# A perceiver block on one core: 22 of the 28 leading max steps are moved beside the second batch's K and V projections

## The chip, the core and the metric

The kernel runs on one core of a Trainium2 chip. The metric is the device time of one execution in microseconds, here the median of three runs. The profile is of one further execution by the hardware profiler. A core has TensorE (PE; its weight loads are shown as PEld), VectorE (DVE), ScalarE (ACT), GpSimd (POOL) and SyncE (SP). Each engine takes its own instructions strictly as they stand in its program, and waits on semaphores that other engines and DMA transfers raise. In this kernel every DMA is issued by SyncE. TensorE's products are written into PSUM, which has eight banks of 128 x 512 fp32.

## The reference, cut to what matters

```python
N, L, E, H = (4, 512, 256, 16)
D = E // H
q = _proj(query, wq); k = _proj(key, wk); v = _proj(value, wv)     # query 2x256x256, key and value 2x4096x256
scores = jnp.einsum('nhqd,nhkd->nhqk', q, k) / D ** 0.5
scores = jnp.where(mask, scores, -jnp.inf)
out = jnp.einsum('nhqk,nhkd->nhqd', jax.nn.softmax(scores, axis=-1), v)
...
x = x + _L0_xattn_ref(_layernorm(x), ctx_1024, ctx_1024, ..., mask)
x = x + _L0_attn_ref(_layernorm(x), ...)
x = x + _L0_ffn_ref(_layernorm(x), ...)
```

It is a cross attention of 256 queries over 4096 keys in 2 batches and 16 heads, then a small self attention within groups of 16 rows, then a feed-forward part with 8 experts. Only the first of the three is touched by the change.

## The kernel before, in words

**Projections.** The context (2 batches x 4096 rows x 256) is taken in 16 chunks of 512 rows, chunks 0 to 7 for the first batch and 8 to 15 for the second. For a chunk c SyncE loads `ctx_raw` (two buffers), ScalarE copies it rounded to `ctx_high` (`high_chunk`), VectorE takes the rest as `ctx_low` (`low_chunk`), and TensorE makes each product of high and low parts by three matmuls. K goes in two halves e = 0, 1 of 128 output rows, six matmuls of 512 columns each; V in two halves v = 0, 1 of twelve matmuls of 256 columns each. ScalarE copies a finished K half from PSUM to `kp` (high part), VectorE writes the low part, and SyncE stores both parts to `k_parts` in DRAM. VectorE copies the V halves from PSUM to `V`. In the first batch ScalarE and VectorE also turn a slice of the mask per chunk into `mask_int`, `mask_turned` and `mask_bias`. V has four PSUM banks, so that two chunks alternate; K has one bank for each half. The walk over the chunks is a hardware loop written once for all engines (`all_chunks`): chunks 0 to 7, the transposes of x, chunks 8 and 9, the query projection, chunks 10 to 13, SyncE's first loads of queries and keys (`load_first`), chunks 14 and 15.

**Attention.** The 32 heads (2 batches x 16) are 16 pairs. A pair is worked in 16 steps; a step is one unit of 512 keys of one head for all 256 queries in the score part, or 1024 keys for 128 queries in the max part. Altogether there are 256 steps. For each step a

- the max part (`scores_for_max(a, c)`, c = 0, 1, L1001) multiplies queries by keys into `ps_a` (two buffers), and VectorE reduces it with the mask to row maxima (`maxima`, L792). After the 16 steps of a pair `negate_max` makes `neg_max`, GpSimd splits it (`split_max`, L475, L477), TensorE turns it into rows (`turn_max`, L1019), and ScalarE copies these beside the queries (`copy_rows`, L594).
- the score part (L1029 for the mask, L1042 for the product), LEAD_A - LEAD_B = 23 steps later, gives scores with the maximum already taken off; ScalarE exponentiates (L585), GpSimd masks every second unit (L469), and five steps later TensorE multiplies by V (`values`, L1057).

TensorE's order is `step(s)` for s from -LEAD_A = -28 to 255: step s holds the max part of s + 28, the score part of s + 5 and the values of s. So 22 steps, s = -28 to -7, hold a max part alone; at s = -6 `turn_max(0)` comes first, and from s = -5 the score part runs too. The max part of step a waits in `a_max` for the maximum of step a - 2, because `ps_a` has two buffers.

**Keys and queries** are read back from DRAM: `load_keys(half)` brings 2048 keys of a pair by six DMAs of 16 rows x 8 KB, `load_queries(pair)` brings a pair's queries by six DMAs of 16 KB. A half serves eight steps. There are five key buffers: `kst_first`, which has memory of its own, and four in `kst_late`, which lie on the memory of the projection's buffers and so can be filled only when these are done. In each key buffer GpSimd sets two groups of two rows to one (L462, two memsets for each buffer). GpSimd does the memsets of the four late buffers one after another, and `split_max(0)` stands behind them.

## Time and profile before

| | us |
|---|---|
| median of 3 runs | 734.28 |
| lowest, highest | 732.39, 739.56 |
| the profiled execution's own time | 733.12 |
| its span | 731.3 |
| busy PE, DVE, ACT, POOL | 680.6, 501.7, 417.7, 397.3 |
| projections (first to last matmul) | 7.7 to 105.6 |
| first max step to first `turn_max` | 114.0 to 144.4 |

The span is the time from the first to the last recorded instruction; the profiled execution's own time is 1.8 us longer, and lies 1.2 us under the median. A matmul's recorded duration is longer than what it adds in a row of matmuls, so the distance between starts is what counts. The granted clock is given as a share of full speed: 1.00 is 2.4 GHz and 0.50 is 1.2 GHz.

### The profile page before, as it was taken

The numbers are of one execution on the slowest core, as the hardware profiler recorded it, in microseconds if no ns is written. First come the engines' busy times: TensorE is split into PE (matmuls) and PEld (weight loads), VectorE is DVE, ScalarE is ACT, GpSimd is POOL, SyncE is SP. The second block draws the span as 40 slices with busy tenths as digits, with TensorE's granted clock in tenths as the row PEclk, the third lists the DMA queues.
The fourth block names the chain that finished last, engine by engine and source line by source line (L and its number), as shares of the span: only waits on it lengthen the run. The fifth ranks groups of instructions, "written<-read, shape, count | busy, mean of one in ns | idle before, by whom it ended". The sixth has DMA issues, their size and how long they took to land.

```text
span 731.3 us, 14850 instructions
## 1 busy us (share of the span) xinstructions
PE 680.6 (93%) x5836; PEld 448.2 (61%) x5836; DVE 501.7 (69%) x835; ACT 417.7 (57%) x754; POOL 397.3 (54%) x232
## 2 busy tenths in 40 slices
PE   5999975899999999999999999999969599999997
PEld 4998972355555555555555555555545478888887
DVE  5887655968888888888888888886032665555543
ACT  3554320058777777777777877778733344444431
POOL 5000005358788878888788878787832423333310
PEclk9999995559999999999999999999989699999999
DMA  8886959813445453635386854510002202222000
GB/s 299 300 290 242 305 139 197 105 28 61 76 62 85 57 88 50 93 51 92 60 157 134 130 89 66 78 16 2 1 1 87 86 0 87 87 86 86 0 0 30
DMA packets 29790, 71.38 MB, mean 98 GB/s; under 512 B 6433, under 2 KB 14114, under 8 KB 25506
## 3 DMA queue, kind: packets, MB, share of 16 engines
q1 hardware_dynamic: 29730, 70.55, 42.6%
q8 instruction: 41, 0.67, 0.4%
q14 instruction: 19, 0.16, 0.1%
HBM read 52.18 MB, written 18.35 MB: 96 GB/s over the span
## 4 chain that ended last, share of the span: by engine, by line
PE 76%; issue 9%; DVE 5%; ACT 3%; POOL 3%; SPq 2%; DMA 2%; ACTq 0%; POOLq 0%; DVEq 0%
PE ps_v L1057 19%; PE ring L1042 16%; PE ps_a L1001 9%; PE ring L1029 6%; PE ps_a L939 4%; PE ps_a L940 4%; PE ps_a L941 4%; PE ring L939 2%; PE ring L941 2%; PE ring L940 2%; PE ring L1067 2%; ACT up_high L631 2%; SPq L355 1%; DVE V L902 1%; DVE xn L792 1%
## 5 line engine op out<-in xcount | busy, mean ns | idle before, releaser
L792 DVE CUSTOM_DVE_ANT_0 xn<-ps_a,mask_bias 128x1024 bf16<-128x1024 f32 x256 | 312.4, 1225 | 73.3 <-PE ps_a L1001 70.1
L469 POOL TENSOR_TENSOR probs<-probs,mask_int 128x1024 int32<-128x1024 int32 x128 | 301.5, 2377 | 77.4 <-ACT probs L585 76.4
L585 ACT ACTIVATE probs<-ring 128x512 f32<-128x512 f32 x512 | 276.3, 596 | 73.5 <-PE ring L1042 60.3
L1057 PE MATMUL ps_v<-probs,V 128*17 128x256 f32 x2048 | 160.8, 388 | 1.1 <-POOL probs L469 1.1
L1001 PE MATMUL ps_a<-kst_late,qst 50*128 50x512 f32 x400 | 156.5, 477 | 5.2 <-DMA kst_late<-k_parts 2.8
L1042 PE MATMUL ring<-qst,kst_late 50*128 50x256 f32 x800 | 148.2, 305 | 0.0
L1042 PEld LDWEIGHTS ring<-qst,kst_late 50*128 50x128 f32 x800 | 107.0, 185 | 63.7 <-ACT probs L585 35.3
L1001 PEld LDWEIGHTS ps_a<-kst_late,qst 50*128 50x128 f32 x400 | 64.1, 199 | 14.7 <-DVE unit_max L792 9.8
L939 PE MATMUL ps_a<-xnT_high,up_high 128*128 128x512 f32 x128 | 51.9, 405 | 10.8 <-DVE V L902 8.4
L1057 PEld LDWEIGHTS ps_v<-probs,V 128*17 128x17 f32 x2048 | 34.4, 95 | 36.5 <-POOL probs L469 1.6
L905 DVE TENSOR_TENSOR hid_low<-V,hid_high 128x512 fp32r<-128x512 f32 x32 | 40.9, 1277 | 22.4 <-ACT hid_high L679 22.4
L505 POOL TENSOR_TENSOR down_low<-V,down_high 128x1024 fp32r<-128x1024 f32 x8 | 19.3, 2417 | 67.3 <-ACT down_high L639 67.3
L1029 PE MATMUL ring<-mask_turned,ident_bf 64*64 64x512 bf16 x512 | 54.4, 407 | 0.0
L1001 PE MATMUL ps_a<-kst_first,qst 50*128 50x512 f32 x112 | 43.7, 484 | 9.9 <-DMA kst_first<-k_parts 8.2
L940 PE MATMUL ps_a<-xnT_low,up_high 128*128 128x512 f32 x128 | 51.0, 398 | 0.0
L941 PE MATMUL ps_a<-xnT_high,up_low 128*128 128x512 f32 x128 | 50.7, 396 | 0.0
L502 POOL TENSOR_TENSOR up_low<-V,up_high 128x2048 fp32r<-128x2048 f32 x8 | 36.8, 4600 | 22.6 <-ACT up_high L631 19.6
L462 POOL MEMSET kst_late<- 2x2048 f32 x8 | 14.4, 1799 | 58.0 <-DMA k_parts<-kp 57.6
L1042 PE MATMUL ring<-qst,kst_first 50*128 50x256 f32 x224 | 45.2, 326 | 0.0
L1029 PEld LDWEIGHTS ring<-mask_turned,ident_bf 64*64 64x64 bf16 x512 | 14.9, 104 | 49.0 <-ACT probs L585 47.7
L1042 PEld LDWEIGHTS ring<-qst,kst_first 50*128 50x128 f32 x224 | 33.0, 204 | 18.4 <-ACT probs L585 10.4
L679 ACT ACTIVATE hid_high<-V 128x512 fp32r<-128x512 f32 x32 | 20.2, 633 | 42.1 <-DVE V L902 42.1
(182 smaller groups left out, 1014.8 us busy)
## 6 DMA issues: line engine op xcount, KB each, us to landing
kst_late<-k_parts SPq DMA_DIRECT2D x150, 128.0 KB, 4.7
k_parts<-kp SPq DMA_DIRECT2D x32, 512.0 KB, 4.0
ctx_raw<-ctx_in SPq DMA_DIRECT2D x16, 512.0 KB, 4.9
V<-up_w SPq DMA_DIRECT2D x8, 1024.0 KB, 4.8
kst_first<-k_parts SPq DMA_DIRECT2D x42, 128.0 KB, 4.4
V<-down_w SPq DMA_DIRECT2D x8, 512.0 KB, 3.8
qst<-q_parts SPq DMA_DIRECT2D x96, 16.0 KB, 4.4
V<-mask_k SPq DMA_DIRECT2D x1, 1024.0 KB, 9.8
```

What stands on the lines that cost most here:

```text
L469: pool.tensor_tensor(tile.bitcast(I32), tile.bitcast(I32), keep, ALU.mult).then_inc(pool_masked, 1)
L502: pool.tensor_tensor(up_low[:, s], up_sb[:, s], up_high[:, s].bitcast(F32), ALU.subtract).then_inc(up_split, 1)
L585: act.activation(probs[:, g % PROBS, c * 512:(c + 1) * 512], ring[:, TURN["scores", g, c] % RING, :], ACT.Exp).then_inc(ring_done, 1)
L792: dve.tensor_tensor_reduce(unused[:, a % 2 * 1024:(a % 2 + 1) * 1024], ps_a[:, a % 2, :], mask_bias[:, t, keys * 1024:(keys + 1) * 1024], ...
L905: dve.tensor_tensor(hid_low[:, e % 2, f, :], hid[:, f % 2, :], hid_high[:, e % 2, f, :].bitcast(F32), ALU.subtract).then_inc(hid_split, 1)
L939: pe.matmul(out, high, to_high, start=start, stop=False)
L940: pe.matmul(out, high, to_low, start=False, stop=False)
L941: return pe.matmul(out, low, to_high, start=False, stop=stop)
L1001: ins = pe.matmul(ps_a[:, a % 2, c * 512:(c + 1) * 512], qst[base:base + ROWS, slot, t * P:(t + 1) * P], kst(half)[base:base + ROWS, at:at ...
L1029: pe.matmul(bank[GROUP_ROWS * h:GROUP_ROWS * (h + 1), :], ident_bf[rows, rows], bias[rows, h * 512:(h + 1) * 512], start=True, stop=False, ...
L1042: ins = pe.matmul(bank[:, k * Q:(k + 1) * Q], kst(half)[base:base + ROWS, key:key + P], qst[base:base + ROWS, slot, :], start=not masked, ...
L1057: ins = pe.matmul(ps_v[32 * k:32 * k + D + 1, side * Q:(side + 1) * Q], V[:, n, u * UT + k, :], probs[:, g % PROBS, k * Q:(k + 1) * Q], st ...
```

## The change

The hardware loops go: every engine's walk over the 16 chunks is written out. In it

- **Max steps.** `BESIDE` puts the max parts of steps 0 to 21 (`EARLY` = 22) into chunks 9 to 15: one, three, three, three, four, four, four. On TensorE they stand behind the two K halves and the two V halves of the chunk, on VectorE before and between the low parts of K and before `low_chunk`. The main loop starts at s = 22 - 28 = -6.
- **PSUM.** K moves to two banks of `ring`, V to the third bank of `ring` and to `ps_v`: one bank for each half of V. `ps_a` is free for the max steps (and for the turned x and the queries before).
- **V copies** move from VectorE (L750) to ScalarE.
- **Queries early.** x is transposed after chunk 1 and the queries are projected after chunk 2; SyncE stores them after chunk 3.
- **Keys early.** After chunk 7 SyncE waits for all K stores of the first batch, and then loads key half 0 and the queries of pair 0. Key half 1 follows chunk 8, key half 2 chunk 12, queries 1, 2 and 3 chunks 9, 10 and 14. Halves 3 and 4 come behind chunk 15. In SyncE's order the context load of a later chunk stands behind these.
- **Memory.** The late key buffers 1 and 2 now lie on `qp` and `kp_odd`. `kp_odd` serves the odd chunks up to 11; chunks 12 to 15 all use `kp_main`. GpSimd sets the one-rows of late buffers 1 and 2 early, and those of 3 and 4 when the last projection is done.

```diff
+BESIDE = {9: 1, 10: 3, 11: 3, 12: 3, 13: 4, 14: 4, 15: 4}
+EARLY = sum(BESIDE.values())
+def k_buffer(c):
+    return 1 if c % 2 and c <= LAST_ODD else 0
+K_BANK, V_BANK = (ring[:, 0, :], ring[:, 1, :]), (ring[:, 2, :], ps_v[:, :])
...
@@ sync
+            for c in range(CHUNKS):
+                serve_chunk(c)
+                if c == 3:
+                    serve_q()
+                if c == NC - 1:
+                    sp.wait_ge(max_rows_clear, 1)
+                    sp.wait_ge(q_out, 16 * PARTS * KIN)
+                    batch_stored()
+                    load_keys(0)
+                    load_queries(0)
+                if c == NC:
+                    load_keys(1)
+                if c == LAST_ODD + 1:
+                    for e in range(2):
+                        sp.wait_ge(k_out[1][e], 16 * k_uses(LAST_ODD) + 16)
+                    load_keys(2)
+                if c in (NC + 1, NC + 2, CHUNKS - 2):
+                    load_queries(1 if c == NC + 1 else 2 if c == NC + 2 else 3)
+            sp.wait_ge(v_ps, 2 * CHUNKS)
...
+            for half in range(3, HALVES):
                 load_keys(half)
@@ gpsimd
             for slot in range(1, HALVES):
+                if slot == 1:
+                    pool.wait_ge(q_out, 16 * PARTS * KIN)
+                elif slot == 2:
+                    for e in range(2):
+                        pool.wait_ge(k_out[1][e], 16 * k_uses(LAST_ODD) + 16)
+                elif slot == 3:
+                    pool.wait_ge(v_ps, 2 * CHUNKS)
@@ scalar, store_kv
+                    if k_uses(c):
+                        act.wait_ge(k_out[j][e], 16 * k_uses(c))
+                    act.wait_ge(k_ps, 2 * c + e + 1)
+                    act.activation(kp[j][:, e, 0, :], K_BANK[e], ACT.Copy).then_inc(kh_ready, 1)
...
+                for v in range(2):
+                    act.wait_ge(v_ps, 2 * c + v + 1)
+                    act.activation(V[...], V_BANK[v]..., ACT.Copy).then_inc(v_stored[v], 1)
+                if c < CHUNKS - 2:
+                    high_chunk(c + 2)
@@ vector
+            for c in range(CHUNKS):
+                beside = list(early_steps(c))
+                for a in beside[0:1]:
+                    maximum(a)
+                low_k(c, 0)
+                for a in beside[1:2]:
+                    maximum(a)
+                low_k(c, 1)
+                for a in beside[2:]:
+                    maximum(a)
+                if c < CHUNKS - 2:
+                    low_chunk(c + 2)
@@ tensor
+                project_k(c, 0)
+                for a in beside[0:1]:
+                    early_max(a)
+                project_k(c, 1)
+                for a in beside[1:2]:
+                    early_max(a)
+                project_v(c, 0)
+                for a in beside[2:3]:
+                    early_max(a)
+                project_v(c, 1)
+                for a in beside[3:]:
+                    early_max(a)
...
+            for s in range(EARLY - LEAD_A, STEPS):
                 step(s)
```

Three places of the order in which instructions stand. SyncE before, from the end of the loop over chunks 10 to 13: the queries of four pairs, the first keys, then the K stores of chunk 14.

```order
L292 REGISTER_ALU
L292 COMPARE_AND_BRANCH
L355 DMA qst<-q_parts 16x256 [waits k_out01,max_rows_clear,k_out00,q_out]
L355 DMA qst<-q_parts 16x256 x23
L346 DMA kst_first<-k_parts 16x2048 x6
L337 DMA k_parts<-kp 128x2x512 [waits kl_ready0]
```

SyncE now, from chunk 7's last K store: keys and queries, chunk 8 (context 10, K stores), key half 1, then context 11.

```order
L339 DMA k_parts<-kp_odd 128x2x512 [waits kl_ready1]
L348 DMA kst_first<-k_parts 16x2048 [waits k_out01,k_out10,k_out00,k_out11,q_out,max_rows_clear]
L348 DMA kst_first<-k_parts 16x2048 x5
L357 DMA qst<-q_parts 16x256 x6
L334 DMA ctx_raw<-ctx_in 128x1024 [waits ctx_split]
L339 DMA k_parts<-kp_main 128x2x512 [waits kl_ready0]
L339 DMA k_parts<-kp_main 128x2x512 [waits kl_ready1]
L348 DMA kst_late<-k_parts 16x2048 x6
L334 DMA ctx_raw<-ctx_in 128x1024 [waits ctx_split]
```

So six key DMAs now stand ahead of each of the context loads 10 and 11, and the queries' ahead of context 10 too. VectorE before, one chunk of the second batch (in the loop of chunks 10 to 13):

```order
L745 TENSOR_TENSOR kp<-ps_a,kp 128x512 [waits kh_ready]
L743 REGISTER_ALU
L745 TENSOR_TENSOR kp<-ps_a,kp 128x512 [waits kh_ready]
L750 ISA [waits v_ps]
L750 COPY V<-ps_a 128x16x2x16
L735 ISA
L736 TENSOR_TENSOR ctx_low<-ctx_raw,ctx_high 128x1024 [waits ctx_high_ready]
```

VectorE now, the end of chunk 9 (its `low_chunk`, which is of chunk 11) and chunk 10 up to its second maximum (`kp_main`, steps 1 and 2 at L800):

```order
L766 TENSOR_TENSOR kp_odd<-ring,kp_odd 128x512 [waits kh_ready] x2
L759 TENSOR_TENSOR ctx_low<-ctx_raw,ctx_high 128x1024 [waits ctx_high_ready]
L800 ISA xn,unit_max<-ps_a,mask_bias 128x1024 [waits a_ps]
L800 ISA unit_max 128x1
L766 TENSOR_TENSOR kp_main<-ring,kp_main 128x512 [waits kh_ready]
```

The V copies are gone from VectorE, and the maximum of step 1 stands behind a `ctx_low` that waits for the context of chunk 11. GpSimd before, from its memset of V's ones to the first split maxima:

```order
L454 MEMSET V 128x512 [waits w_split,masks_ready,consts]
L462 MEMSET kst_late 2x2048 [waits k_out10,k_out11,v_ps,v_ones]
L462 MEMSET kst_late 2x2048 x7
L475 CAST neg_parts<-neg_max 128x4 [waits max_ready,ones_set]
L477 TENSOR_TENSOR neg_parts<-neg_max,neg_parts 128x4 [waits neg_high]
```

GpSimd now:

```order
L481 MEMSET kst_late 2x2048 [waits q_out,v_ones]
L481 MEMSET kst_late 2x2048
L481 MEMSET kst_late 2x2048 [waits k_out11,k_out10]
L481 MEMSET kst_late 2x2048
L481 MEMSET kst_late 2x2048 [waits v_ps]
L481 MEMSET kst_late 2x2048 x3
L494 CAST neg_parts<-neg_max 128x4 [waits max_ready,ones_set]
L496 TENSOR_TENSOR neg_parts<-neg_max,neg_parts 128x4 [waits neg_high]
```

Of the eight memsets four now stand before the end of the projections; the other four still stand behind the last V product and ahead of the first split.

## Rows read from the trace of the kernel before

**Rows 1.** Stretches: us, then busy us (count) of each engine, granted clock, DMA share, GB/s

```profile
80.00:94.00 14.00, 14.00 (x95) 12.96 (x94) 10.64 (x14) 5.74 (x9) 0.00 (x0) 1.00 0.87 310
...
118.50:142.50 24.00, 18.47 (x34) 7.96 (x34) 20.18 (x36) 0.00 (x0) 14.78 (x10) 0.50 1.00 131
```

**Rows 2.** TensorE in order of time, last chunks: start us, duration us, line, what

```profile
88.74 0.40 PE L939 MATMUL ps_a<-ctx_high,w_high 128*128 128x512 f32 x1
88.97 0.40 PE L940 MATMUL ps_a<-ctx_low,w_high 128*128 128x512 f32 x1
...
105.48 0.28 PE L941 MATMUL ring<-w_high,ctx_low 128*128 128x256 f32 x1
```

**Rows 3.** TensorE in order of time, from the first max step to the first exponentials

```profile
113.98 1.22 PE L1001 MATMUL ps_a<-kst_first,qst 50*128 50x512 f32 x4 [8.22 <-DMA kst_first<-k_parts]
...
144.35 1.03 PE L1019 MATMUL ring<-ident,neg_parts 128*2 128x128 f32 x8
...
148.39 0.79 PE L1001 MATMUL ps_a<-kst_late,qst 50*128 50x512 f32 x1
```

**Rows 4.** VectorE in order of time: chunk 14 and the first two max steps

```profile
95.66 1.23 DVE L736 TENSOR_TENSOR ctx_low<-ctx_raw,ctx_high 128x1024 fp32r<-128x1024 f32 x1 [0.27 <-ACT ctx_high L527]
96.80 0.69 DVE L745 TENSOR_TENSOR kp<-ps_a,kp 128x512 fp32r<-128x512 f32 x1
...
98.74 0.69 DVE L750 COPY V<-ps_a 128x512 f32<-128x512 f32 x1
...
115.20 1.23 DVE L792 CUSTOM_DVE_ANT_0 xn<-ps_a,mask_bias 128x1024 bf16<-128x1024 f32 x1 [7.88 <-PE ps_a L1001]
...
116.35 1.22 DVE L792 CUSTOM_DVE_ANT_0 xn<-ps_a,mask_bias 128x1024 bf16<-128x1024 f32 x1
```

**Rows 5.** ScalarE in order of time: context and K copies of the last chunks

```profile
94.56 1.06 ACT L527 ACTIVATE ctx_high<-ctx_raw 128x1024 fp32r<-128x1024 f32 x1 [2.27 <-PE ring L941]
96.01 0.60 ACT L539 ACTIVATE kp<-ps_a 128x512 fp32r<-128x512 f32 x1 [0.38 <-PE ps_a L941]
```

**Rows 6.** SyncE's DMA issues in order of time: start us, time to issue, line

```profile
54.98 0.97 SPq L337 DMA_DIRECT2D k_parts<-kp  x2
...
71.70 2.61 SPq L363 DMA_DIRECT2D q_parts<-qp  x4
...
94.30 11.60 SPq L355 DMA_DIRECT2D qst<-q_parts  x24
105.94 2.73 SPq L346 DMA_DIRECT2D kst_first<-k_parts  x6
...
118.49 10.98 SPq L346 DMA_DIRECT2D kst_late<-k_parts  x24
```

**Rows 7.** DMA issues at 60 to 70 us: count, KB each, median us to landing

```profile
k_parts<-kp SPq DMA_DIRECT2D x4, 512.0 KB, 3.0
ctx_raw<-ctx_in SPq DMA_DIRECT2D x1, 512.0 KB, 4.9
```

**Rows 8.** The same for 106 to 119 us

```profile
k_parts<-kp SPq DMA_DIRECT2D x4, 512.0 KB, 7.1
```

**Rows 9.** GpSimd in order of time

```profile
118.54 14.77 POOL L462 MEMSET kst_late<- 2x2048 f32 x8 [57.61 <-DMA k_parts<-kp]
138.34 0.19 POOL L475 CAST neg_parts<-neg_max 128x4 fp32r<-128x4 f32 x1 [5.04 <-DVE neg_max L799]
```

**Rows 10.** Stretches of 2 us where the granted clock falls and rises

```profile
110.00:112.00 2.00, 0.00 (x0) 0.00 (x0) 0.00 (x0) 0.00 (x0) 0.00 (x0) 0.68 0.98 125
...
160.00:162.00 2.00, 2.00 (x16) 0.96 (x16) 1.10 (x3) 1.08 (x2) 0.13 (x1) 0.52 0.00 0
162.00:164.00 2.00, 2.00 (x27) 1.21 (x24) 1.60 (x4) 1.09 (x2) 2.00 (x1) 1.00 1.05 197
```

**Rows 11.** TensorE in order of time at its start

```profile
7.67 0.80 PE L939 MATMUL ps_a<-ctx_high,w_high 128*128 128x512 f32 x1 [7.67 <-DVE ctx_low L736]
...
11.68 0.43 PE L939 MATMUL ps_a<-ctx_high,w_high 128*128 128x512 f32 x1
```

More of the change, by code:

```diff
@@ L66, with k_uses, early_steps @@
 EPS = 1e-5
+def k_buffer(c):
+    return 1 if c % 2 and c <= LAST_ODD else 0
+def k_uses(c):
+    return sum(k_buffer(d) == k_buffer(c) for d in range(c))
+def early_steps(c):
+    first = sum(n for d, n in BESIDE.items() if d < c)
+    return range(first, first + BESIDE.get(c, 0))
 def unit_of(step):
@@ L242, in perceiver_block @@
         ctx_in_s = [sem(f"ctx_in{j}") for j in range(2)]
-        k_out = [[sem(f"k_out{b}{j}") for j in range(2)] for b in range(B)]
+        k_out = [[sem(f"k_out{j}{e}") for e in range(2)] for j in range(2)]
         q_out = sem("q_out")
@@ L307, in _ @@
         def _(sp):
-            for b in range(B):
-                for j in range(2):
-                    sp.sem_inc(k_out[b][j], 1)
             sp.dma_start(w_raw[:, 0], wk).then_inc(wk_in, 16)
@@ L543, in split_k @@
[L543 to L544 removed]
+                    part = slice(c * POOL_SLICE, (c + 1) * POOL_SLICE)
+                    raw = slice(part.start + len(PE_UNITS) * UT * Q, part.stop + len(PE_UNITS) * UT * Q)
                     act.activation(mask_int_flat[:, part], raw_k_flat[:, raw], ACT.Copy).then_inc(masks_ready, 1)
[L546 to L548 removed]
+                if c == NC:
+                    act.wait_ge(masks_ready, 3 * NC)
@@ L800, in negate_max, with maximum @@
                                   unit_max[:, pair % 2], AX, ALU.max, negate=True).then_inc(max_ready, 1)
+            def maximum(a):
+                maxima(a)
+                if a % PAIR_STEPS == PAIR_STEPS - 1:
+                    negate_max(a // PAIR_STEPS)
+            for c in range(CHUNKS):
+                beside = list(early_steps(c))
[7 more added lines that the diff above has]
+                    maximum(a)
+                if c < CHUNKS - 2:
+                    low_chunk(c + 2)
+                if c < NC:
+                    read_masks(c)
+                if c == 2:
+                    split_q()
+                if c == NC - 1:
+                    dve.wait_ge(masks_ready, 3 * NC)
+            for n in range(NE):
+                ins = dve.memset(rank[:, n:n + 1], float(NE - n))
+            mark(ins)
+            mark(dve.memset(ones_row[:], 1.0))
+            dve.wait_ge(v_stored[1], CHUNKS)
+            dve.memset(ps_v[:, :], 0.0).then_inc(pv_clear, 1)
             def normalise(b):
@@ L819, in add_attention @@
                 return dve.tensor_tensor(xs[:, t, :], xs[:, t, :], projected(t), ALU.add)
-            for a in range(STEPS):
-                maxima(a)
-                if a % PAIR_STEPS == PAIR_STEPS - 1:
-                    negate_max(a // PAIR_STEPS)
+            for a in range(EARLY, STEPS):
+                maximum(a)
             dve.wait_ge(max_ready, PAIRS)
@@ L1115, in step @@
                     values(s)
-            for s in range(-LEAD_A, STEPS):
+            for s in range(EARLY - LEAD_A, STEPS):
                 step(s)
```

215 lines of the change are left out of this document (90 added, 125 removed).

## The prediction

> **What bounds the kernel now.** I read the page's slices first (TensorE is busy nearly everywhere but at 105 to 145 us, and its granted clock is low there), then the stretches and each engine in order of time around that hole. From 8 to 105.6 us TensorE is the bound of the projections: three chunks run from 88.74 to 105.60 (the last matmul starts at 105.48 and takes 0.12), 5.62 us each [rows 2]. Then it waits 8.2 us for the first keys [rows 3], and from 114.0 to 144.3 runs max steps alone. These are paced by VectorE, whose maxima start 1.15 us apart and pair up at about 1.27 [rows 4], and by six key DMAs for each half. From about 148 us on TensorE is the bound again until the cross attention ends. The clock falls to half at about 110.7, in the idle time after 105.6, and comes back at about 162 [rows 10]. So 22 max steps lie on the path beside nothing, and 39 us pass between the last projection and `turn_max(0)`. In the projections VectorE and ScalarE have room (10.6 and 5.7 us busy in 14 [rows 1]); the DMA engines have little (0.87 busy [rows 1]).
>
> **My anchor.** I measure by one matmul: the max part of step 24, in s = -4. It starts at 148.39 before [rows 3]. From there both kernels hold the same work in the same order. So the gain is 148.39 less its new start.
>
> **Projections, without any wait.** The query projection and the turned x only change place. Thus T, the end of the projections, was 105.6 and becomes 105.6 + 22 steps x 2 matmuls of 512 columns x 0.23 us (88.74 to 88.97 [rows 2]) = 105.6 + 10.1 = 115.7. Chunk 8 now starts at 60.6 (105.6 - 8 x 5.62). A chunk takes 6.1 us with one step beside it, 7.0 with three, 7.5 with four.
>
> Covered, at no cost: the V copies on ScalarE. No row has them there; the nearest are its K copy from PSUM at 0.60 [rows 5] and VectorE's own V copy at 0.69 [rows 4]. With either, ScalarE has 2 x 0.60 + 2 x 0.69 + 1.06 = 3.6 us in a second-batch chunk, and 4.3 with the mask slice; it would need 1.3 us for each copy to bind. VectorE with four maxima: 4 x 1.2 + 2 x 0.69 + 1.23 = 7.4 us against 7.5, so it is level with TensorE, with no slack. SyncE's four query stores take 2.6 us [rows 6] in chunk 3, against a context load that is wanted two chunks later. The loop branches that go are worth nothing where TensorE binds. A single bank for each V half is free again 0.6 us after its product and is wanted 4 us later.
>
> **First wait: keys for chunk 9.** Chunk 7 starts at 55.0. Its low K parts come last: ScalarE has the V copies and `ctx_high` of chunk 6 (until 1.7 us into the chunk), VectorE then `ctx_low`, about 1.1 of masks and two of 0.69, so that the second store is issued some 5.3 us into the chunk, at 60.3 (before, the stores of chunk 7 went out at 54.98 [rows 6], some 4.3 into theirs). It lands after 3.0 to 7.1 us [rows 7, 8]; the engines are not crowded, I take 4: 64.3. SyncE then issues keys, 2.7 us, and six queries of 0.48 (11.60 / 24 [rows 6]). Six key DMAs need 8.0 us from the first issue to use (105.94 to 113.98 [rows 3, 6]): 72.3, and the queries right behind, 72.4. TensorE is at that max step after half of K, at 60.6 + 5.6 + 1.4 = 67.6. **It waits 4.8 us.**
>
> **Second wait: context 11 for chunk 10.** Key DMAs are slow: 24 of them fill the engines from 118.5 to 142.5 at 131 GB/s, 1.0 us each, against 310 GB/s at 0.87 busy for the projections' traffic [rows 1], 1.5 us for 512 KB. The K stores that were issued behind keys landed only after 7.1 us [rows 8], so transfers are served in turn. SyncE issues context 10 at 70.0, chunk 8's stores, key half 1 at 71.5 to 74.3, and only then context 11. Served: keys 0 until about 71, context 10 until 73, stores until 76, keys 1 until 82, context 11 until 83 and landed by about 84. Context 10 lands at 74.9 (4.9 us [rows 7]), and with 1.06 + 1.23 for its two parts chunk 10 starts at 77.2. Chunk 10 itself doesn't need context 11. But VectorE stands in `low_chunk(11)`, ahead of the maximum of step 1, and TensorE's max part of step 3 waits for that maximum. That is 84.0 + 1.1 + 1.2 + 1.2 = 87.5; TensorE arrives at 77.2 + 3 x 1.4 + 2 x 0.46 = 82.4. **It waits 5.1 us**, and what is queued behind it is half of V and the next chunk. Context 12 is then in time.
>
> **Third wait: context 15 for chunk 14**, of the same kind behind key half 2. SyncE issues that half about 8.5 us into chunk 12 (which starts at 96.5), at 105.0 to 107.8, and context 15 behind it; served by 113.5, landed by 114.7. Its two parts and the maximum of step 14 end at 118.2. TensorE, at the third max part of chunk 14 (starts 111.0), wants it at 116.0. **It waits 2.2 us.** The sum of the waits is 12.1, so T = 127.8.
>
> For the key DMAs there is a rule as well. They write 16 rows at a time. The Trainium skill (SBUF — State Buffer, section "Door 1: The DMA port swizzle") says that DMA bandwidth goes by how many of 16 ports the partitions reach, and gives 104 GB/s for partitions 0 to 15; the trace has 131 GB/s [rows 1], so it agrees in kind. By the page's figure a half would take 7.6 us in place of 5.9, and my three waits would each grow by about 1.7, to a T near 133; I go by the row.
>
> **After the projections.** GpSimd's four last memsets wait for the last V product and take 7.4 us (8 in 14.77 [rows 9]), the split behind them 0.5 (138.34 on [rows 9], the cast of 0.19 and its companion), so `turn_max(0)` starts at T + 7.5, the last V product being 0.5 before T. In the trace before, the memsets lay beside max steps. From `turn_max` to the anchor are 4.0 us (144.35 to 148.39 [rows 3]): T + 11.5. The other way in is key half 3: chunk 15's last K store lands at about T + 3.5, keys 8.0 later: T + 11.5. Neither alone would give much. The anchor is at 127.8 + 11.5 = 139.3.
>
> **Sum.** 148.4 - 139.3 = 9.1 us. The profiled execution took 733.1, so 724.0; the median of the runs lies 1.2 above it, so 725.2. I say **725**. The clock doesn't enter: TensorE idles 7 us after T, as it did 8 us after 105.6, so it falls here too, and in the trace it came back at 162, 13.5 us after the anchor [rows 3, 10]. At the start it came back 4.0 us after the first matmul (7.67 to 11.68, where the spacing changes [rows 11]). If it did so here, some 9.5 us at half speed would be saved, with steps of 2.1 us in place of 1.5, or 2.7 us: to the low side of the range.
>
> **Rivals.**
>
> *Only the first wait, or none.* If context loads pass the keys on the DMA engines, VectorE is never held: T = 120.5, the anchor 132.0, the gain 16.4: 717 profiled, **718**. For it: a single SyncE queue spreads over 16 engines, and no row shows a context load behind keys. Against: rows 8. With no wait at all T is 115.7, and the time 713.
>
> *The one K buffer.* Chunks 12 to 15 share `kp_main`: store landed, ScalarE's copy 0.6, a maximum that VectorE may be in, up to 1.2, the low part 0.7, issue. With 4 us to landing that is about 6.8, under the 7.5 of a chunk; with 7.1 [rows 8], behind keys and context, 9.9. Three times 2.4 is 7.2 more: **732**, hardly a gain.
>
> *Slower, by the clock.* Two waits of 4.8 and 5.1 us lie close to the idle time after which the clock fell before (105.6 to 110.7, 5.1 us [rows 2, 10]). If it falls in chunk 9 or 10 and rises after some 4 us of dense matmuls, it costs 2 us at most, partly in the shadow of the second wait. But between 114 and 162 it stayed low for 48 us, while TensorE worked in pieces. Each microsecond of chunk work at half clock costs a half; this turns the gain into a loss once chunks 10 to 15 stay low for 18 us or more, and all of chunks 11 to 15 low would cost 36 us less the waits they swallow: some **755**. The section "HAM oscillation — how this bites in real kernels" of the skill's page TensorE: Matmul & The Clock Gate tells of such a kernel, whose clock falls again at each DMA wait between short bursts of matmuls. Against it: the projections' matmuls come without a gap, and at the start they won the clock back in 4.0 us [rows 11].
>
> That the change doesn't do what it says can be left out: in the order of instructions 22 max parts do stand between the chunks.
>
> **Chances.** The forecast's own case (T from 125 to 131, 721 to 729) 0.50; context passing the keys 0.24; no wait 0.04; the K buffer or longer landings, 729 to 734, 0.15; the clock, or something that makes it slower, 0.07. The range that holds 8 in 10 is 715 to 732. A difference of 1% is about what a measurement of this kernel can tell from none; that is 727.0 here. Of the forecast's case two thirds lie below it: faster 0.33 + 0.24 + 0.04 = 0.61, slower by over 1% 0.05, the rest 0.34.
>
> **What would show it.** The last projection matmul near 128 us; a wait of TensorE near 67.6 for `kst_first`, ending near 72.4; one before step 3 near 82 us that ends with a maximum, which itself ended a wait of VectorE for `ctx_high` and of ScalarE for the context; `turn_max(0)` 7.5 us behind the last V product with GpSimd in its memsets; the anchor near 139. I am wrong in size if the context loads of chunks 10 and 11 land in 5 us, and wrong in sign if the granted clock is 0.5 through several chunks.

## The result, and the profile after

The changed kernel takes 730.8 us (median of 20 runs, 727.3 to 739.0) against 733.6 (20 runs of the kernel before in the same session, 732.0 to 740.7): ratio 0.9946, 95% interval 0.9925 to 0.9967. That is a gain of 4.0 us by the ratio, which leaves out the two longest executions of the changed kernel (739.0) as slow ones; the medians are 2.8 us apart. I had forecast 9.1. The time of 730.8 lies inside my range of 715 to 732, near its upper end, and above the forecast's own case (721 to 729). The profiled execution took 727.33, with a span of 725.6 against 731.3, and it is the fastest of the 20; its anchor came 5.95 us earlier than before.

TensorE in order of time, the changed kernel: the first max step, one K half of chunk 14 with the step behind it, and the way from the last early step to the anchor (L1035 is `scores_for_max`, L1053 `turn_max`).

```profile
71.59 1.19 PE L1035 MATMUL ps_a<-kst_first,qst 50*128 50x512 f32 x2 [5.35 <-DMA qst<-q_parts]
...
112.77 0.50 PE L975 MATMUL ring<-ctx_high,w_high 128*128 128x512 f32 x1
...
114.03 0.40 PE L977 MATMUL ring<-ctx_high,w_low 128*128 128x512 f32 x1
114.36 0.74 PE L1035 MATMUL ps_a<-kst_late,qst 50*128 50x512 f32 x2
115.02 0.50 PE L975 MATMUL ring<-ctx_high,w_high 128*128 128x512 f32 x1
...
121.83 0.50 PE L975 MATMUL ring<-ctx_high,w_high 128*128 128x512 f32 x1
...
130.23 0.73 PE L1035 MATMUL ps_a<-kst_late,qst 50*128 50x512 f32 x2
138.40 1.02 PE L1053 MATMUL ring<-ident,neg_parts 128*2 128x128 f32 x8 [7.44 <-POOL neg_parts L496]
...
142.44 0.79 PE L1035 MATMUL ps_a<-kst_late,qst 50*128 50x512 f32 x1
```

These answer to [rows 2, 3]. The anchor is at 142.44 (before 148.39), `turn_max(0)` at 138.40 (before 144.35), and T, the end of the last early step, at 131.0. Look at the distances around 114.36. In a row of K matmuls a start follows the last by 0.23. Here the step's first matmul is 0.33 behind the K matmul, its two take 0.66 together, and the first K matmul behind them takes 0.34 (the next starts at 115.36): 0.10 + 0.20 + 0.11 more than four distances of 0.23. The whole chunk shows it as well: without steps one takes 5.62 us, chunk 14 with four takes 9.06 (112.77 to 121.83), so **a step costs 0.86 us, not 0.46**.

ScalarE, VectorE, SyncE and GpSimd in order of time, the changed kernel.

```profile
73.21 1.06 ACT L548 ACTIVATE ctx_high<-ctx_raw 128x1024 fp32r<-128x1024 f32 x1 [7.72 <-DMA ctx_raw<-ctx_in]
...
77.87 0.62 ACT L568 ACTIVATE V<-ring 128x512 f32<-128x512 f32 x1 [1.53 <-PE ring L977]
...
81.75 1.06 ACT L548 ACTIVATE ctx_high<-ctx_raw 128x1024 fp32r<-128x1024 f32 x1 [1.85 <-DMA ctx_raw<-ctx_in]
```

```profile
82.84 1.23 DVE L759 TENSOR_TENSOR ctx_low<-ctx_raw,ctx_high 128x1024 fp32r<-128x1024 f32 x1 [4.97 <-ACT ctx_high L548]
83.98 1.22 DVE L800 CUSTOM_DVE_ANT_0 xn<-ps_a,mask_bias 128x1024 bf16<-128x1024 f32 x1
```

```profile
62.26 3.53 SPq L348 DMA_DIRECT2D kst_first<-k_parts  x6
65.83 2.73 SPq L357 DMA_DIRECT2D qst<-q_parts  x6
68.60 0.42 SPq L334 DMA_DIRECT2D ctx_raw<-ctx_in  x1
...
70.06 4.58 SPq L348 DMA_DIRECT2D kst_late<-k_parts  x6
74.69 0.42 SPq L334 DMA_DIRECT2D ctx_raw<-ctx_in  x1
```

```profile
130.36 7.35 POOL L481 MEMSET kst_late<- 2x2048 f32 x4 [27.32 <-PE ps_v L977]
137.78 0.19 POOL L494 CAST neg_parts<-neg_max 128x4 fp32r<-128x4 f32 x1
```

Against [rows 4 to 6, 9]: the V copy on ScalarE took 0.62. The chain that I described stands here: ScalarE waits for context 11 until 81.75, VectorE for ScalarE until 82.84, and the maximum of step 1 follows at 83.98. But TensorE came late itself: chunk 10 started at 79.10, its third max part waited about 0.2 us. Behind T there is nothing on TensorE for 7.4 us, and GpSimd is in its four memsets all that time.

Stretches of the changed kernel (columns as in [rows 1]).

```profile
70.00:72.00 2.00, 0.41 (x1) 0.44 (x2) 0.00 (x0) 0.00 (x0) 0.00 (x0) 0.60 0.85 217
...
76.00:78.00 2.00, 2.00 (x14) 2.00 (x13) 1.87 (x4) 0.47 (x2) 0.00 (x0) 0.69 0.96 160
...
134.00:136.00 2.00, 0.00 (x0) 0.00 (x0) 0.00 (x0) 0.00 (x0) 1.89 (x3) 0.82 1.08 131
...
154.00:156.00 2.00, 2.00 (x17) 1.07 (x16) 1.10 (x3) 1.09 (x2) 0.07 (x1) 0.56 0.00 0
156.00:158.00 2.00, 2.00 (x27) 1.21 (x24) 1.67 (x5) 1.09 (x2) 2.00 (x1) 1.00 1.05 201
```

The clock fell to half during the first wait (70 to 72) and rose again at about 77.2, 5.6 us after work began. It fell again at 134 to 136, in the gap behind T, and was back at about 155.7, 13 us after the anchor, as before [rows 10].

### The profile page after: what moved, and what is told of

The parts are those of the page before. It is cut to its first block, busy times and chain, and to the rows that moved or that the text cites. A ratio compares the mean times of both kernels' runs of the same rounds, so it can differ in the third digit from the quotient of the medians.

```text
span 725.6 us, 14619 instructions
## 1 busy us (share of the span) xinstructions
PE 678.9 (94%) x5836; PEld 446.5 (62%) x5836; DVE 479.7 (66%) x803; ACT 435.2 (60%) x786; POOL 397.2 (55%) x232
## 4 chain that ended last, share of the span: by engine, by line
PE 71%; issue 12%; DVE 5%; ACT 4%; POOL 3%; DMA 3%; SPq 2%; ACTq 0%; POOLq 0%; DVEq 0%
PE ps_v L1091 19%; PE ring L1076 16%; PE ps_a L1035 8%; PE ring L1063 6%; PE ring L975 3%; PE ring L976 3%; PE ring L977 3%; PE ring L1101 2%; PE ps_a L975 2%; PE ps_a L976 2%; PE ps_a L977 2%; ACT up_high L658 2%; POOL kst_late L481 1%; DMA ctx_raw<-ctx_in 1%; DVE V L938 1%
## 5 line engine op out<-in xcount | busy, mean ns | idle before, releaser
L800 DVE CUSTOM_DVE_ANT_0 xn<-ps_a,mask_bias 128x1024 bf16<-128x1024 f32 x256 | 313.2, 1224 | 74.4 <-PE ps_a L1035 71.2
L1035 PE MATMUL ps_a<-kst_late,qst 50*128 50x512 f32 x400 | 151.3, 459 | 0.0
L1035 PEld LDWEIGHTS ps_a<-kst_late,qst 50*128 50x128 f32 x400 | 61.7, 190 | 4.2 <-DVE unit_max L800 1.7
L975 PE MATMUL ps_a<-xnT_high,up_high 128*128 128x512 f32 x128 | 51.9, 406 | 10.6 <-DVE V L938 8.4
L1035 PE MATMUL ps_a<-kst_first,qst 50*128 50x512 f32 x112 | 41.7, 451 | 5.4 <-DMA qst<-q_parts 5.4
L759 DVE TENSOR_TENSOR ctx_low<-ctx_raw,ctx_high 128x1024 fp32r<-128x1024 f32 x16 | 19.6, 1225 | 40.7 <-ACT ctx_high L548 40.7
```

Of the source, the lines that this page charges most:

```text
L800: dve.tensor_tensor_reduce(unused[:, a % 2 * 1024:(a % 2 + 1) * 1024], ps_a[:, a % 2, :], mask_bias[:, t, keys * 1024:(keys + 1) * 1024], ...
L975: pe.matmul(out, high, to_high, start=start, stop=False)
L1035: ins = pe.matmul(ps_a[:, a % 2, c * 512:(c + 1) * 512], qst[base:base + ROWS, slot, t * P:(t + 1) * P], kst(half)[base:base + ROWS, at:at ...
```

## The experiments

**1. Each early max matmul issued twice.** It asks whether the price is one of the matmul or one of leaving the projections for another kind of matmul. The second issue repeats the first product into the same bank, so the result stays.

```diff
-                ins = pe.matmul(ps_a[:, a % 2, c * 512:(c + 1) * 512], qst[...], kst(half)[...], start=True, stop=True)
+                for _ in range(times):      # 2 for steps 0 to 21
+                    ins = pe.matmul(ps_a[:, a % 2, c * 512:(c + 1) * 512], qst[...], kst(half)[...], start=True, stop=True)
```

> The changed kernel with each of the 44 matmuls of the early max steps issued twice in a row (the same product into the same place, so the output doesn't change). In the profile of the changed kernel a max step beside a chunk costs TensorE 0.86 us (chunks with four steps are 9.06 apart, with three 8.18, without any 5.62), where I had put 2 x 0.23 = 0.46. Theory A, a switch: a matmul of 512 columns still costs 0.23, and the other 0.40 is paid once for each excursion from the 128-row matmuls to the 50-row tile and back. Then a doubled step costs 0.86 + 0.46 = 1.32, and chunks 14 and 15 take 5.62 + 4 x 1.32 = 10.9 us. Theory B, the matmul itself: one of these costs 0.43 at full clock. Then a doubled step costs 1.72 and those chunks take 12.5 us. T, the end of the last max part beside a chunk, comes 10 us later under A and 19 us later under B.

One run: 739.3, span 737.5. TensorE in chunk 14:

```profile
120.29 0.50 PE L975 MATMUL ring<-ctx_high,w_high 128*128 128x512 f32 x1
...
121.55 0.40 PE L977 MATMUL ring<-ctx_high,w_low 128*128 128x512 f32 x1
121.88 1.20 PE L1036 MATMUL ps_a<-kst_late,qst 50*128 50x512 f32 x4
123.00 0.50 PE L975 MATMUL ring<-ctx_high,w_high 128*128 128x512 f32 x1
```

Four matmuls take 1.12 in place of 0.66 for two: the added ones cost 0.23 each. Chunk 14 took 10.91 us (120.29 to 131.20), as theory A said, and chunks of three steps took 9.6 (5.62 + 3 x 1.32). So a step is 2 x 0.23 for its columns and **0.40 for the excursion**, the same with two matmuls in it and with four.

The weight loads of the changed kernel, around another step between two K halves, show where the 0.40 lies:

```profile
104.76 0.19 PEld L977 LDWEIGHTS ring<-ctx_high,w_low 128*128 128x128 f32 x1
105.31 0.29 PEld L1035 LDWEIGHTS ps_a<-kst_late,qst 50*128 50x128 f32 x2 [0.36 <-issue]
105.97 0.19 PEld L975 LDWEIGHTS ring<-ctx_high,w_high 128*128 128x128 f32 x1 [0.37 <-issue]
```

Within the K stream a load starts 0.23 ahead of its own matmul, beside the matmul before it (104.76, its matmul at 104.99). The step's first load and the first K load behind it start only with their own matmuls (105.31 and 105.97, the starts of both), after 0.36 and 0.37 without a load. So at both changes of shape the load no longer runs ahead. That this is what costs the 0.40 fits, but no run here separates it from another cause.

**2. Steps in pairs.** The same steps in two places of a chunk: two behind both K halves, the others behind both V halves; VectorE takes its maxima behind the two low K parts.

```diff
                 project_k(c, 0)
-                for a in beside[0:1]:
-                    early_max(a)
                 project_k(c, 1)
-                for a in beside[1:2]:
+                for a in beside[0:2]:
                     early_max(a)
                 project_v(c, 0)
-                for a in beside[2:3]:
-                    early_max(a)
                 project_v(c, 1)
-                for a in beside[3:]:
+                for a in beside[2:]:
```

> The changed kernel with the early max steps of a chunk in two places in place of up to four: two behind both K halves, the rest behind both V halves; on VectorE all maxima stand behind both low parts of K. Nothing else differs. Theory A (each excursion from the 128-row matmuls costs 0.40): a chunk of four takes 5.62 + 2 x 0.40 + 8 x 0.23 = 8.3 us in place of 9.06, a chunk of three 7.8 in place of 8.18, so T falls by 3.4 us, and the time by 3 (0.4 to 0.5%). Theory B (the matmul itself is dear): no change in the chunks, the time the same within 0.5 us. Rival in between: the second maximum of a pair finds VectorE busy and TensorE waits for it, which would eat what is saved.

Median 725.3 (4 runs, 723.6 to 730.6), ratio to the kernel before 0.9898 (0.9854 to 0.9942): 3.5 us below the changed kernel by the ratios, though the two intervals just overlap. TensorE in order of time:

```profile
110.56 0.28 PE L973 MATMUL ps_v<-w_high,ctx_low 128*128 128x256 f32 x1
110.77 0.84 PE L1031 MATMUL ps_a<-kst_late,qst 50*128 50x512 f32 x4
111.54 0.51 PE L971 MATMUL ring<-ctx_high,w_high 128*128 128x512 f32 x1
```

Chunks of four steps took 7.4 and 7.7 us, less than I expected. Behind K four matmuls even took 0.67 us (107.04 to 107.71), what two take in the changed kernel. Two steps of a pair lie on different rows of the array (0 to 49 and 64 to 113), in experiment 1 the four lay on the same rows and took 1.12: the difference shows that products on different row groups run side by side. The Trainium skill (TensorE: Matmul & The Clock Gate, section "Why this matters for your kernels") says this of matmuls with few rows that lie in distinct groups of 32; the trace agrees, for 50 rows, with 0.67 against 1.12. A pair costs 0.91 to 1.03 us, a step about 0.48. Not all of it reached the end: a wait of 2.5 us for a maximum came up at 87.2, since the pairs leave VectorE less time, and T was 126.6 in place of 131.0, 4.4 us earlier where I expected 3.4.

**3. No early steps, all else as changed.**

```diff
-BESIDE = {9: 1, 10: 3, 11: 3, 12: 3, 13: 4, 14: 4, 15: 4}
+BESIDE = {}
```

> The changed kernel with no max step beside the chunks (all 28 lead alone, as before), everything else of the change kept: walk written out, K and V in their new banks, V copies on ScalarE, queries and the first three key halves early. T should be near 59 + 8 x 5.62 = 104 us if nothing but the max steps makes the second batch longer; the context load behind the keys may hold chunk 10 by up to 3 us (ready at 75.5, wanted at 70.3), so 104 to 108. Then 28 max steps alone at 1.27 us; the keys are there for 24 of them, so the wait of 8 us for the first keys is gone. turn_max(0) at T + 2 + 22 x 1.27 = T + 30, against T + 39 in the kernel before. Anchor (the first matmul of max step 24) at T + 34 = 140 to 142, much as in the changed kernel (142.4): time 725 to 729. If so, the early max steps themselves bring nothing, and the gain of the whole change is that the keys come early.

A miss: median 746.0 (5 runs, 738.0 to 747.2), ratio 1.0154 (1.0138 to 1.0171). The projections did not end near 104 but at 119.8. TensorE, then ScalarE:

```profile
76.49 0.77 PE L975 MATMUL ring<-ctx_high,w_high 128*128 128x512 f32 x1 [5.60 <-DVE kp_odd L766]
...
112.56 0.77 PE L975 MATMUL ring<-ctx_high,w_high 128*128 128x512 f32 x1 [3.11 <-DVE kp_main L766]
```

```profile
73.43 1.06 ACT L548 ACTIVATE ctx_high<-ctx_raw 128x1024 fp32r<-128x1024 f32 x1 [7.52 <-DMA ctx_raw<-ctx_in]
...
82.86 1.06 ACT L548 ACTIVATE ctx_high<-ctx_raw 128x1024 fp32r<-128x1024 f32 x1 [6.41 <-DMA ctx_raw<-ctx_in]
...
109.50 1.06 ACT L548 ACTIVATE ctx_high<-ctx_raw 128x1024 fp32r<-128x1024 f32 x1 [4.77 <-DMA ctx_raw<-ctx_in]
```

Context loads behind keys hold ScalarE for 7.5 and 6.4 us; K copies stand behind that, and TensorE waits for its K bank: 5.6 us at 76.49, and 1.3 at 85.92. The wait of 3.1 us before chunk 15 is of the same kind, my third wait: the context of chunk 15, issued at 102.84 behind key half 2, holds ScalarE until 109.50, VectorE splits it from 110.59, and only then writes the low part of K that TensorE waits for. A wait of 0.6 at 97.96 stands behind a context as well. The one K buffer holds ScalarE three times, 1.7 us in all, and no wait of TensorE ends with it. The waits of TensorE are 10.6 us; in two more places its clock was at half (74 to 82 and 112 to 116), which lost 5.1. Together they are the 15.8 us by which T missed 104.

The changed kernel has only 8.0 us of such delays (5.35 for the first keys, 2.4 by the clock behind that wait, 0.2). So of 15.8 us about half lies in the shadow of the first wait and of the longer chunks: 22 steps of 0.86 are 18.9 us of TensorE, and T moved only from 119.8 to 131.0. Without the early steps, all the rest of the change together is a loss of 1.5%.

**4. Keys and queries one chunk later, behind context 10.**

```diff
-BESIDE = {9: 1, 10: 3, 11: 3, 12: 3, 13: 4, 14: 4, 15: 4}
+BESIDE = {10: 3, 11: 3, 12: 4, 13: 4, 14: 4, 15: 4}
...
-                if c < CHUNKS - 2:                       # sync, serve_chunk
+                if c < CHUNKS - 2 and c != NC:
...
                 if c == NC - 1:
+                    sp.wait_ge(ctx_split, NC + 1)
+                    sp.dma_start(ctx_raw[:, 0], ctx_in[NC + 2]).then_inc(ctx_in_s[0], 16)
                     sp.wait_ge(max_rows_clear, 1)
...
-                if c == NC:
+                if c == NC + 1:
                     load_keys(1)
...
-                if c in (NC + 1, NC + 2, CHUNKS - 2):
-                    load_queries(1 if c == NC + 1 else 2 if c == NC + 2 else 3)
+                if c in (NC + 2, NC + 3, CHUNKS - 2):
+                    load_queries(1 if c == NC + 2 else 2 if c == NC + 3 else 3)
```

> The changed kernel with SyncE's order mended: the context load of chunk 10 is issued before the first keys, key half 1 after the context of chunk 11, and the early max steps begin in chunk 10 (3, 3, 4, 4, 4, 4), so that no one waits for keys. In the changed kernel TensorE waited 5.35 us for them in chunk 9, its clock fell to half and cost 2.4 more. My theory: both go, T falls by 5.35 + 2.4 + 0.2 = 8 us (131.0 to 123), the granted clock is 1.00 from 60 us until T, and the time falls by 7 to 8 us against the changed kernel. Rival: the wait only moves (context 10 or 11 lands late behind something else, or VectorE with four maxima in four chunks becomes the bound), and T falls by 3 us or less.

Median 724.7 (4 runs, 723.6 to 726.9), ratio 0.9861 (0.9844 to 0.9877). TensorE, VectorE, ScalarE:

```profile
72.53 0.71 PE L1037 MATMUL ps_a<-kst_first,qst 50*128 50x512 f32 x2 [0.33 <-DMA qst<-q_parts]
...
79.68 0.50 PE L1037 MATMUL ps_a<-kst_first,qst 50*128 50x512 f32 x1 [2.58 <-DVE unit_max L802]
```

```profile
77.26 1.22 DVE L761 TENSOR_TENSOR ctx_low<-ctx_raw,ctx_high 128x1024 fp32r<-128x1024 f32 x1 [7.90 <-ACT ctx_high L550]
78.41 1.22 DVE L802 CUSTOM_DVE_ANT_0 xn<-ps_a,mask_bias 128x1024 bf16<-128x1024 f32 x1
```

```profile
76.17 1.06 ACT L550 ACTIVATE ctx_high<-ctx_raw 128x1024 fp32r<-128x1024 f32 x1 [4.72 <-DMA ctx_raw<-ctx_in]
```

The first wait is gone (0.33), and the second appears as I had described it, context, ScalarE, VectorE, maximum, TensorE, with 2.6 us. The clock fell here too, behind that wait (0.61 and 0.54 in two stretches of 2 us, 1.7 us lost). The first wait of the changed kernel and its clock were 5.35 + 2.4; less 0.33, 2.6 and 1.7 that leaves 3.1, and T is 127.8, 3.2 earlier. For T the rival was nearly right: most of the wait only moved. By the ratios the time fell by 6.2 us even so, more than T did, and the profiled execution, the slowest of the four, has a span of 725.1, only 0.5 below the changed kernel's. What held that span back is the clock behind the anchor, which is taken up after run 6; why the other three gained as much as they did (spans 721.9 to 723.0, mean clock 0.969) no trace shows.

**5. GpSimd splits the first maxima ahead of its last memsets.** Nothing else changes.

```diff
                 elif slot == 3:
+                    pool.wait_ge(ones_set, 2 * slot)
+                    split_max(0)
+                    pool.wait_ge(neg_ready, 1)
                     pool.wait_ge(v_ps, 2 * CHUNKS)
...
-            split_max(0)
             for g in range(STEPS):
```

> GpSimd splits the first pair's maxima ahead of the memsets of key slots 3 and 4 (four memsets, 7.35 us in the changed kernel's trace) instead of behind them. Theory A (both branches behind the end T of the projections end together: the memsets at T+7.4 and key half 3, whose load needs the same slot and is issued at T, at T+11.4): the turned maxima start within about 1 us of T, in place of 7.44 us of waiting, but the max step that reads key half 3 stays within 1 us of T+11.4, so the time falls by 0 to 1 us. Theory B (the memsets alone hold the path): that step comes some 7 us earlier and the time falls by 7 us. Slower by up to 2 us is possible under A if the memsets, now later, hold the load of key half 3.

```profile
133.85 0.61 PE L1055 MATMUL ring<-ident,neg_parts 128*2 128x128 f32 x8 [2.37 <-DVE ps_v L840]
...
139.84 0.76 PE L1037 MATMUL ps_a<-kst_late,qst 50*128 50x512 f32 x1 [2.02 <-issue]
```

`turn_max(0)` came at T + 2.4 in place of T + 7.4, the anchor at T + 8.4 in place of T + 11.4, and TensorE stood 2.0 us before it. The trace names no releaser for this wait; keys are what fits: SyncE issued the last keys at 131.66 (T + 0.2), and half 3 would have been there 8.2 later, near the 8.0 of [rows 3, 6]. The truth lies between my theories: GpSimd held the path, and behind it 3.0 us were to be had before key half 3 held it. Median 727.4 (10 runs, 725.6 to 736.1), ratio 0.9905 (0.9857 to 0.9954), which overlaps with the changed kernel's interval. The profiled span is 725.8, no shorter than the changed kernel's.

**6. Late buffers.** In addition, slot 3 (it lies on `ctx_raw`) is cleared and loaded once the last context is split; only slot 4 waits for the last V product.

```diff
+                if c == CHUNKS - 2:
+                    sp.wait_ge(ctx_split, CHUNKS)
+                    load_keys(3)
             sp.wait_ge(v_ps, 2 * CHUNKS)
...
-            for half in range(3, HALVES):
-                load_keys(half)
+            load_keys(4)
...
                 elif slot == 3:
-                    pool.wait_ge(v_ps, 2 * CHUNKS)
+                    pool.wait_ge(ctx_split, CHUNKS)
+                elif slot == 4:
+                    pool.wait_ge(ones_set, 2 * slot)
+                    split_max(0)
+                    pool.wait_ge(neg_ready, 1)
+                    pool.wait_ge(v_ps, 2 * CHUNKS)
```

> As the run before, and key slot 3, which lies on the context's raw buffer, is cleared and loaded as soon as the context's last split is done (within chunk 14 or 15) and no longer at T; key half 4 alone waits for T. Everything ahead of T stays as in the changed kernel (T about 131). Theory A: nothing behind T waits for GpSimd or for key half 3, so the anchor (the first matmul of max step 24) comes at about T+4 in place of T+11.4, 7.4 us earlier, and with no gap of 7 us the granted clock has no fall there, which is worth some 3 us more: 720 to 723 us, 7 to 11 below the changed kernel. Theory B (what follows T is limited by VectorE's maxima and the key half 4 that still waits): 4 us or less. Against it: the two loads in chunks 14 and 15 share the DMA rings with the last keys' write-backs.

```profile
137.27 0.79 PE L1039 MATMUL ps_a<-kst_late,qst 50*128 50x512 f32 x1
```

The anchor is at T + 5.7, 5.2 us before that of the changed kernel, but the span only 2.7 shorter (722.9 against 725.6), and the median of 728.8 (10 runs, 724.5 to 733.8; ratio 0.9925, 0.9887 to 0.9963) is no better than that of run 5. The gap on TensorE had shrunk to 2.4 us, yet the clock fell at 136 to 138 all the same and stayed low until 153.1. My expectation that a shorter gap would keep it up was wrong. It was low for 15.8 us behind the anchor against 13.3 in the changed kernel, which gives back 1.2 us; the other 1.3 lie behind the cross attention. TensorE began what follows it at 523.87 in run 6 and at 527.89 in the changed kernel, 4.0 us apart. The stretches behind that, the changed kernel's and then run 6's:

```profile
528.00:532.00 4.00, 3.19 (x18) 2.63 (x19) 1.77 (x6) 1.38 (x4) 0.00 (x0) 0.90 0.00 0
532.00:536.00 4.00, 3.86 (x15) 2.96 (x14) 1.27 (x5) 2.08 (x3) 0.00 (x0) 0.67 0.00 0
```

```profile
524.00:528.00 4.00, 3.19 (x15) 2.62 (x16) 1.51 (x5) 1.38 (x4) 0.00 (x0) 0.67 0.00 0
528.00:532.00 4.00, 3.86 (x12) 2.79 (x11) 1.18 (x3) 1.13 (x3) 0.00 (x0) 0.50 0.00 0
```

The same work ran at half clock for 3.4 us in one and 6.6 in the other. Between 524 and 548 the changed kernel was at half clock for 6.9 us in all, run 6 for 10.2, and runs 4 and 5 for 13.6 and 13.7. The anchors of runs 4 and 5 came 3.15 and 2.6 us earlier than the changed kernel's. Some 1.2 us of that went in each within the cross attention, where the clock came back later behind the anchor, and 1.5 and 1.6 behind it, in work that none of the changes touches. So 0.5 us of span was left in run 4 and nothing in run 5.

**7 and 10. Pairs, later keys and late buffers together.** The diffs of 2, 4 and 6 in one kernel, run in two sessions.

> Max steps in two places of a chunk (the pairs of e2), keys and queries one chunk later behind context 10 (e4), and the late buffers (e6) together. If the three are separate terms: T about 124 (e4 measured 127.7 with four places a chunk, pairs save some 0.4 to 0.8 a chunk), anchor at T+4 = 128 against 142.4, and the clock up throughout behind it: 711 to 715 us. If the waits behind VectorE grow when the steps stand in pairs (2.5 us each in e2 and e4), 716 to 719.

> The same kernel as e7, for an interval: 712 to 717 us with single runs to 722, the ratio to the kernel before 0.970 to 0.978. If the clock's fall late in e7's profiled run (TensorE busy throughout, clock from 1.00 to 0.50 near 498 us) was chance, a profiled run with a mean granted clock of 0.967 or more shows it nowhere but at the waits, and its span is 712 to 716.

Medians 716.4 (4 runs, 714.3 to 722.1; ratio 0.9728, 0.9658 to 0.9798) and 715.9 (6 runs, 714.2 to 717.7; ratio 0.9745, 0.9708 to 0.9783). This beats both kernels, the changed one by some 15 us, and lies where I had put it if the waits behind VectorE grow (716 to 719): TensorE waited 4.5 us for a maximum in run 7 (at 81.41) and 3.7 in run 10. T is 121.5 and 122.1, and `turn_max(0)` now waits 3.4 us for the clearing of `ps_v` on VectorE (L840), which has the last maxima to finish first. The two profiled executions have their anchors at 129.32 and 129.29, and yet spans of 720.3 and 713.1. Stretches of run 7, then the same place of run 10:

```profile
496.00:498.00 2.00, 2.00 (x21) 1.18 (x21) 0.00 (x0) 0.99 (x4) 1.75 (x1) 1.00 0.03 8
498.00:500.00 2.00, 2.00 (x16) 1.18 (x15) 0.00 (x0) 1.42 (x3) 0.36 (x1) 0.71 0.00 0
500.00:502.00 2.00, 2.00 (x16) 0.64 (x14) 0.00 (x0) 1.08 (x2) 2.00 (x2) 0.50 0.00 0
...
520.00:522.00 2.00, 2.00 (x24) 0.74 (x20) 0.00 (x0) 0.00 (x0) 0.97 (x1) 0.50 0.00 0
```

```profile
498.00:500.00 2.00, 2.00 (x23) 1.27 (x24) 0.00 (x0) 1.72 (x4) 0.36 (x1) 1.00 0.00 0
```

In run 7 the clock goes to half near 498.6, late in the cross attention, with TensorE busy for 2.00 of every 2 us ahead of it, and stays there for over 20 us. Run 10 has the same work without a fall there, and its matmuls from 494 to 498.61 start within 0.01 us of run 7's. Run 7 began what follows the cross attention at 522.91, run 10 at 513.76: the fall cost 9.1 us, of which 1.9 came back behind it, where run 10 was the one with more time at half clock. The 7.2 us of difference come from nothing in the program.

**8. The changed kernel again.** No diff.

> The changed kernel again, for its scatter on this chip: 727 to 733 us; T at 130.5 to 132, chunk 8 to start at 59 to 60, a chunk with three max steps 8.2 and one with four 9.0, the clock to fall in chunk 9 for 4 to 8 us and behind T for some 20 us.

One run: 728.2, span 726.4, T 131.8, anchor 143.31. It lies where it was expected.

**9. The second batch's V copies back on VectorE.** One part of the change undone.

```diff
-                if c == NC:                              # scalar, store_kv
-                    act.wait_ge(masks_ready, 3 * NC)
-                for v in range(2):
+                for v in range(2 if c < NC else 0):
...
                 low_k(c, 1)                              # vector
-                for a in beside[2:]:
+                if c >= NC:
+                    store_v(c, 0)
+                for a in beside[2:3]:
+                    maximum(a)
+                if c >= NC:
+                    store_v(c, 1)
+                for a in beside[3:]:
                     maximum(a)
```

> The changed kernel with one part undone: the second batch's V copies are back on VectorE, each half between two maxima. In the changed kernel VectorE is busy about 7.1 of 9 us in chunks 11 to 15, and two copies at 0.69 add 1.4. Theory A (the copies were hidden on either engine, TensorE sets the chunk): chunks of three steps stay at 8.2 and of four at 9.1, T at 131 to 132, time within 1 us of the changed kernel. Theory B (ScalarE's copies were needed): VectorE is full at 8.5 to 8.9 of 9.1 us, its waits on TensorE and TensorE's on it add up, chunks of four grow to 9.5 to 10 and T to 133 to 135; the time 2 to 4 us longer.

VectorE's share, run 9 and then the changed kernel, over the same nine microseconds:

```profile
95.00:104.00 9.00, 9.00 (x49) 6.68 (x50) 8.67 (x14) 2.26 (x3) 3.61 (x2) 1.00 0.66 244
```

```profile
95.00:104.00 9.00, 9.00 (x50) 6.71 (x49) 6.38 (x11) 3.26 (x5) 3.60 (x2) 1.00 0.67 244
```

VectorE is at 8.7 of 9 us and TensorE still has no gap; T = 131.8, median 730.8 (10 runs, 728.3 to 732.6), ratio 0.9953 (0.9927 to 0.9979), the same as the changed kernel. Theory A: with steps at 0.86 us, TensorE sets the chunk, and the place of the V copies is worth nothing that these runs can tell.

## Why the predicted gain came out too high

By its own steps, T first. I had 127.8; it was 131.0.

| term | forecast | measured | moves T by |
|---|---|---|---|
| a max step on TensorE | 0.46 | 0.86 | 22 x 0.40 = +8.8 |
| clock in chunk 9 (first max matmul 71.59, chunk 10 due at 76.7) | none | 79.10 | +2.4 |
| first wait | 4.8 | 5.35 | +0.55 |
| chunk 8 starts | 60.6 | 59.07 | -1.5 |
| second and third wait | 5.1 + 2.2 | 0.2 + 0 | -7.1 |

127.8 + 3.15 = 131.0. The 1.5 us of the fourth row come from the start: TensorE began 0.25 us earlier, and chunk 0 took 7.99 us in place of 9.10, where it had waited 1.3 us before (at 16.77) for VectorE's low part of K.

**The step that failed is the price of a max step in "Projections, without any wait".** I took 0.23 us for each 512 columns from two K matmuls in a row, both of 128 rows, and let the 50-row matmul between them cost the same. Run 1 gives the rest: 0.40 us for each excursion, and no more with four matmuls in it than with two. Run 2, with two excursions in a chunk in place of three or four, bears it out. That alone is 8.8 us, nearly the whole forecast gain. Why a change of shape takes the 0.40 (0.10 ahead, 0.20 within and 0.11 behind) stays open; the rows show only that the weight loads stop running ahead there.

**The second and third wait were the opposite error.** Their chain is real, as the rows at 81.75 to 83.98 and runs 3 and 4 show, but context 11 was in 2.3 us earlier than I had it, and TensorE, slowed by steps and clock, arrived 2.7 later. Longer chunks also swallowed the third. So two errors of 7 to 9 us nearly cancelled in T; that the sum was good to 3.2 us was luck. (The 131 GB/s behind this step is the rate of DMAs to six groups of 16 rows, from rows 0, 16 and 34 and from 64 rows further on, and not of rows 0 to 15 alone, so it says nothing for or against the figure that I set beside it.)

**The first wait** was right in cause and size (5.35 against 4.8, ending at 71.59 against 72.4). The clock falling in it was named as a rival's 2 us and cost 2.4; it should have been in the sum, since the wait of 4.8 lay so close to the 5.1 of before.

**Behind T** `turn_max(0)` at + 7.4 and the anchor at + 11.4 are as forecast. But key half 3 was not level with GpSimd: chunk 15's last K store had landed by T, not T + 3.5, so half 3 was ready at about T + 8.4 (run 5). "Neither alone would give much" was wrong by 3 us.

**From the anchor to the median.** 5.95 us at the anchor gave 5.7 in the span, and no more: the clock came back 13 us behind the anchor as it did before, so the 2.7 us that I held open didn't come. The second term that failed is the 1.2 us from the profiled execution to the median. The profiled execution of the changed kernel was its fastest, and the median lies 3.4 above it. With 3.1 us at the anchor and 0.2 behind it, these 2.2 make up the 5.6 between 725.2 and 730.8. The mean clocks go with the times: executions at 0.967 have spans of 725.6 to 727.0, at 0.965 727.3 to 727.9, at 0.963 728.8 to 730.9, at 0.958 to 0.960 729.2 to 730.2, at 0.953 733.9 and at 0.944 to 0.947 737.2. The traces of runs 4, 5, 6 and 7 show where such time can go: longer stretches at half clock behind the cross attention, or a fall late in it. None of the slower executions of the changed kernel has a trace, so for its own scatter this is likely and not shown.

The one K buffer, my 732 rival, costs nothing here, and held TensorE nowhere in run 3 either, where the chunks are shorter. V copies on ScalarE cost nothing, as said.

## What to carry to other kernels

- Small matmuls slipped into a stream of another shape are priced by the place as well as by their columns: take the distance to the next matmul on both sides from a row where the shapes change, or else keep both ends for the range. Put them together, and next to ones on other rows of the array.
- When work moves beside a stretch that is itself held up by loads, the longer stretch hides a part of these; a wait computed for the old pace must be computed again for the new. Taking the work out again (run 3) shows what it was hiding.
- An unexplained difference in span needs the clock row by row: here 7.2 us between two executions alike to the anchor. A change of 3 us at the anchor can be hidden by it in a single profiled span.

## What was unexpected of the hardware

- A pair of 50-row, 512-column matmuls between 128-row ones costs 0.86 us at full clock, 0.40 more than its columns; four on the same rows 1.32, four on two row groups 0.91 to 1.03 (0.67 between starts behind K).
- The clock can fall to half with TensorE busy throughout (run 7, near 498.6 us), and it fell after a gap of 2.4 us in run 6, some 2.3 us after TensorE was at work again. The same work behind the cross attention ran at half clock for 6.9 us in the changed kernel and for 13.7 in run 5.
- A 512 KB load behind keys was not as late as I had it by its turn in the queue: context 11, issued at 74.69 with six key DMAs ahead of it, was in use at 81.75, 7.1 us later; context 10, behind keys and queries, was in use 4.6 us after its issue at 68.60, no later than the 4.9 of [rows 7] with no keys ahead.
